# Finer interleaving of the convolution steps with the heads of the output projection, and the last weight load as one DMA

## The edit

`conv1` is split into three steps (own rows, halo rows, rows beside), `conv2` into two (own rows, halo rows). In group i the transpose and these five steps of group i-1 stand behind heads 0 to 5, one behind each; in the last group all are one head sooner, so that the transpose comes ahead of head 0. The second convolution of group i-1 is thus always done in group i. The last load of `wout_w`, before in two halves with a semaphore each, is one DMA. The number of matmuls and the bytes loaded are the same. The diff:

```diff
--- before.py
+++ after.py
@@ -78,8 +78,6 @@
     else:
         ORDER += [("w_k", _h)] + _wv[:_a] + [("w_q", _h)] + _wv[_a:_b] + [("w_v", _h)] + _wv[_b:]
 OUT_P_AT = [0, 4, 12, 28]
-CONV2_AT, TRANSPOSE_AT, CONV1_AT = 0, 1, 4
-LATE_CONV2_AT = 6
 AHEAD = {max(2 * k - 1, 0): k for k in range(WOP)}
 for _i in range(GROUPS):
     if _i in AHEAD:
@@ -382,7 +380,6 @@
         s_c2 = sem("conv2_ready")
         s_fin = sem("result_ready")
         s_st = [sem(f"result_stored{k}") for k in range(2)]
-        s_last_half = sem("first_columns_of_last_load")
 
         block = ctx.enter_context(nc.Block())
         mm = nc.tensor.matmul
@@ -513,12 +510,7 @@
                 k = n % len(out_ring)
                 last = lying[k][1] if n < len(out_ring) else PLACE["wout_w", n - len(out_ring)]
                 sp.wait_ge(s_used, last + 1)
-                if n < WOW - 1:
-                    sp.dma_start(out_ring[k][:, :], a["wout_w"][n]).then_inc(s_out_slot[k], 16)
-                    return
-                half = OSLOT // 2
-                sp.dma_start(out_ring[k][:, 0:half], a["wout_w"][n][:, 0:half]).then_inc(s_last_half, 16)
-                sp.dma_start(out_ring[k][:, half:], a["wout_w"][n][:, half:]).then_inc(s_out_slot[k], 16)
+                sp.dma_start(out_ring[k][:, :], a["wout_w"][n]).then_inc(s_out_slot[k], 16)
 
             def out_p_load(k):
 
@@ -897,14 +889,9 @@
 
                 n = i * H + h
                 k = n % len(out_ring)
-                if n < WOW - 1:
-                    pe.wait_ge(s_out_slot[k], 16 * (n // len(out_ring) + 1))
-                else:
-                    pe.wait_ge(s_last_half, 16)
+                pe.wait_ge(s_out_slot[k], 16 * (n // len(out_ring) + 1))
                 w = out_ring[k]
                 for j in range(GC):
-                    if n == WOW - 1 and j == GC // 2:
-                        pe.wait_ge(s_out_slot[k], 16 * (n // len(out_ring) + 1))
                     ins = mm(banks[B_OW[i % 2]][WT * j:WT * j + WT, 0:OCOLS], wfT[:, (h % 2) * 4 + h // 2, :],
                              w[:, OCOLS * j:OCOLS * j + OCOLS], start=h == 0, stop=h == H - 1)
                 ins.then_inc(s_used, 1)
@@ -919,22 +906,32 @@
                     ins = transpose(banks[B_OT][0:rows, k * P:k * P + P], wf_st[:, i % 2, k * P:k * P + rows], ident[:, :])
                 ins.then_inc(s_oT, 1)
 
-            def conv1(i):
-
-
-                part = conv1_part(i)
-                at = whole(part)
-                n = at[3]
-                o = banks[B_C1][:, 0:2 * n * RB].rearrange("p (h k) -> p h k", h=2)
+            def conv1_bank(i):
+                return banks[B_C1][:, 0:2 * conv1_part(i)[2] * RB].rearrange("p (h k) -> p h k", h=2)
+
+            def conv1_own_rows(i):
+
+                if i == 0:
+                    pe.wait_ge(s_tmain, 1)
+                    pe.wait_ge(s_tside, 1)
+                    pe.wait_ge(s_cpad, 1)
                 pe.wait_ge(s_ya, i + 1)
                 if i > 0:
                     pe.wait_ge(s_z, i)
                 for k in range(3):
-                    mm(o, toep[:, 0, k, :], flat(columns(y_sb, *at, k - 1)), start=k == 0, stop=False)
+                    mm(conv1_bank(i), toep[:, 0, k, :], flat(columns(y_sb, *whole(conv1_part(i)), k - 1)), start=k == 0, stop=False)
+
+            def conv1_halo_rows(i):
+
                 pe.wait_ge(s_hyv, i + 1)
                 for k, shift in ((3, -1), (4, 1)):
-                    ins = mm(o, toep[:, 0, k, :], flat(columns(halo_y, *at, shift)), start=False, stop=k == 4)
+                    ins = mm(conv1_bank(i), toep[:, 0, k, :], flat(columns(halo_y, *whole(conv1_part(i)), shift)), start=False, stop=k == 4)
                 ins.then_inc(s_c1, 1)
+
+            def conv1_beside(i):
+
+                at = whole(conv1_part(i))
+                n = at[3]
                 if i > 0:
                     pe.wait_ge(s_hza, i)
                 for k, src, shift in [(k, y_sb, k - 1) for k in range(3)] + [(3, halo_y, -1), (4, halo_y, 1)]:
@@ -943,17 +940,22 @@
                                  windows(src, at, shift)[g], start=k == 0, stop=k == 4)
                 ins.then_inc(s_c1x, 1)
 
-            def conv2(i):
+            def conv2_bank(i):
+                return banks[B_C2][:, 0:2 * conv2_part(i)[2] * RB].rearrange("p (h k) -> p h k", h=2)
+
+            def conv2_own_rows(i):
 
                 pe.wait_ge(s_z, i + 1)
                 if i >= 2:
                     pe.wait_ge(s_fin, finished(i - 1))
-                at = whole(conv2_part(i))
-                o = banks[B_C2][:, 0:2 * at[3] * RB].rearrange("p (h k) -> p h k", h=2)
                 for kw in range(3):
-                    mm(o, toep[:, 1, kw, :], flat(columns(z_sb, *at, kw - 1)), start=kw == 0, stop=False)
+                    mm(conv2_bank(i), toep[:, 1, kw, :], flat(columns(z_sb, *whole(conv2_part(i)), kw - 1)), start=kw == 0, stop=False)
+
+            def conv2_halo_rows(i):
+
                 pe.wait_ge(s_hzv, i + 1)
-                mm(o, toep[0:96, 1, 3, :], flat(columns(halo_z, *at, 0, slice(0, 96))), start=False, stop=True).then_inc(s_c2, 1)
+                mm(conv2_bank(i), toep[0:96, 1, 3, :], flat(columns(halo_z, *whole(conv2_part(i)), 0, slice(0, 96))),
+                   start=False, stop=True).then_inc(s_c2, 1)
 
             def last_conv2():
 
@@ -975,23 +977,30 @@
                     patch_output(AHEAD[i])
                 if i == 0:
                     pe.wait_ge(s_wfT, 1)
+
+                sooner = 1 if i == GROUPS - 1 else 0
+                if sooner:
+                    window_out_transpose(i - 1)
                 for h in range(H):
                     window_out_head(i, h)
-
-                    if 2 < i < GROUPS - 1 and h == CONV2_AT:
-                        conv2(i - 2)
-                    if i > 0 and h == TRANSPOSE_AT:
+                    if i == 0:
+                        continue
+                    if h + sooner == 0:
                         window_out_transpose(i - 1)
-                    if i > 0 and h == CONV1_AT:
-                        if i == 1:
-                            pe.wait_ge(s_tmain, 1)
-                            pe.wait_ge(s_tside, 1)
-                            pe.wait_ge(s_cpad, 1)
-                        conv1(i - 1)
-                    if i >= GROUPS - 2 and h == LATE_CONV2_AT:
-                        conv2(i - 1)
+                    if h + sooner == 1:
+                        conv1_own_rows(i - 1)
+                    if h + sooner == 2:
+                        conv1_halo_rows(i - 1)
+                    if h + sooner == 3:
+                        conv1_beside(i - 1)
+                    if h + sooner == 4 and i > 1:
+                        conv2_own_rows(i - 1)
+                    if h + sooner == 5 and i > 1:
+                        conv2_halo_rows(i - 1)
             window_out_transpose(GROUPS - 1)
-            conv1(GROUPS - 1)
+            conv1_own_rows(GROUPS - 1)
+            conv1_halo_rows(GROUPS - 1)
+            conv1_beside(GROUPS - 1)
             last_conv2()
```

## What the kernel has to compute

```python
wf = jnp.einsum('...hnv,...hvd->...hnd', nds, wv)
wf = wf + _dwconv(wv, conv_w_w, conv_w_b, WN)
wf = _merge(wf) @ Wout_w                 # the window projection: 8 heads of 128 rows
wfeat = wfeat + wf                       # wfeat: the patch part, through Wout_p
out = wfeat.reshape(b, WN, WN, WS, WS, C).transpose(0, 5, 1, 3, 2, 4).reshape(b, C, SZ, SZ)
y = out + x
...
out = _conv2d_same(y, w1, b1)
out = jax.nn.relu(out)
out = _conv2d_same(out, w2, b2)
return out + y
```

## Where the time went without the edit

| what | value |
|---|---|
| time, median of 3 | 452.08 us (450.45 to 453.71) |
| the profiled execution: its time, span of its slowest core | 451.26 us, 449.5 us (core 4) |
| spans of the 8 cores | 441.2 to 449.5 us |
| PE, DVE, ACT busy | 380.4 us (85%), 227.8 us (51%), 147.3 us (33%) |
| HBM read | 136.49 MB; 306 GB/s over the span with what is written |
| chain of waits by engine | PE 43%, DMA 33%, DVE 20% |
| granted TensorE clock, core 4, mean | 0.920 |
| output heads (L908), 512 matmuls | 46.6 us busy; 18.3 us idle before them, released by the DMA of `out_ring` |

### Profiler output for the unedited kernel

The page is one execution under the profiler, slowest core; times in us unless marked ns, Lnnn a source line. Parts: engine busy times, 40 slices in busy tenths (PEclk is TensorE's granted clock), DMA queues, the critical chain, the costliest instruction groups (busy, mean ns, idle before and its releaser), DMA issues.

```text
span 449.5 us, 7990 instructions; the slowest of 8 cores (441.2 to 449.5 us)
## 1 busy us (share of the span) xinstructions
PE 380.4 (85%) x3258; PEld 262.9 (58%) x3258; DVE 227.8 (51%) x501; ACT 147.3 (33%) x416; POOL 46.4 (10%) x84
## 2 busy tenths in 40 slices
PE   1987895999899959999979879667969987997597
PEld 1873673676676827767657567364824743854154
DVE  2589945817739138175373392956082154071212
ACT  1266742116133131152321422226082063062022
POOL 7017000000000000000000003500220020023000
PEclk9995997799999986999969999959897999998779
DMA  8999999999999999999999999999999999999800
GB/s 184 320 333 337 311 334 321 333 321 324 329 337 319 328 319 344 328 324 324 342 328 312 331 336 331 314 337 331 337 325 332 327 326 331 336 320 311 256 28 24
DMA packets 35781, 138.07 MB, mean 307 GB/s; under 512 B 4048, under 2 KB 4736, under 8 KB 35232
## 3 DMA queue, kind: packets, MB, share of 16 engines
q1 hardware_dynamic: 35408, 136.85, 93.5%
q0 software_dynamic: 272, 0.69, 0.4%
q10 hardware_dynamic: 64, 0.02, 0.0%
HBM read 136.49 MB, written 1.05 MB: 306 GB/s over the span
## 4 chain that ended last, share of the span: by engine, by line
PE 43%; DMA 33%; DVE 20%; ACT 2%; issue 1%; SPq 0%; DVEq 0%; ACTq 0%
DMA ring<-in_w_k 17%; PE pb L681 16%; DMA out_ring<-in_wout_w 14%; PE pb L891 7%; DVE acc L1378 5%; PE pb L741 5%; PE pb L908 3%; PE pb L933 2%; DMA x_sb<-in_x 2%; PE pb L732 2%; PE pb L666 1%; DVE xc L1291 1%; DVE ring_lo L1328 1%; DVE xc L1274 1%; DVE out_p_lo L1402 1%
## 5 line engine op out<-in xcount | busy, mean ns | idle before, releaser
L741 PE MATMUL pb<-ring,xs 128*32 128x256 f32 x1024 | 68.2, 400 | 0.0
L908 PE MATMUL pb<-out_ring,wfT 128*32 128x320 f32 x512 | 46.6, 472 | 18.3 <-DMA out_ring<-in_wout_w 18.3
L1378 DVE SCALAR_TENSOR_TENSOR acc<-vT,consts,acc 128x528 f32<-128x528 f32 (+1 forms) x64 | 56.6, 884 | 1.7
L681 PE MATMUL pb<-fl_hi,w_hi 128*128 128x512 f32 (+1 forms) x176 | 44.6, 398 | 3.5 <-DVE o_sb L1395 2.3
L741 PEld LDWEIGHTS pb<-ring,xs 128*32 128x32 f32 x1024 | 29.7, 113 | 23.6 <-issue 8.8
L681 PE MATMUL pb<-fl_hi,ring_lo 128*128 128x512 f32 (+1 forms) x192 | 42.8, 365 | 0.0
L1366 DVE TENSOR_REDUCE st<-pb 80x4 f32<-80x512 f32 x8 | 5.5, 686 | 72.2 <-PE pb L712 72.2
L681 PEld LDWEIGHTS pb<-fl_hi,w_hi 128*128 128x128 f32 x176 | 31.7, 200 | 17.2 <-issue 7.4
L1328 DVE TENSOR_TENSOR ring_lo<-ring,w_hi 128x1024 fp32r<-128x1024 f32 x22 | 26.7, 1222 | 28.1 <-ACT w_hi L1027 28.1
L681 PE MATMUL pb<-fl_lo,w_hi 128*128 128x512 f32 (+1 forms) x176 | 39.1, 364 | 1.5 <-DVE fl_lo L1351 1.5
L681 PEld LDWEIGHTS pb<-fl_hi,ring_lo 128*128 128x128 f32 x192 | 34.2, 190 | 5.3
(11 more groups left out here) (211 smaller groups left out, 577.6 us busy)
## 6 DMA issues: line engine op xcount, KB each, us to landing
ring<-in_wv_w SPq DMA_DIRECT2D x128, 512.0 KB, 18.4
out_ring<-in_wout_w SPq DMA_DIRECT2D x63, 640.0 KB, 22.1
ring<-in_wqk_w SPq DMA_DIRECT2D x16, 512.0 KB, 19.0
ring<-in_w_k SPq DMA_DIRECT2D x8, 512.0 KB, 17.3
ring<-in_w_q SPq DMA_DIRECT2D x8, 512.0 KB, 17.2
ring<-in_w_v SPq DMA_DIRECT2D x8, 512.0 KB, 16.3
out_p<-in_wout_p SPq DMA_DIRECT2D x4, 1024.0 KB, 16.3
x_sb<-in_x SPq DMA_DIRECT2D x4, 512.0 KB, 8.6
```

Of the source, the lines that this page charges most:

```text
L681: ins = mm(o, w[:, f * D:f * D + D], t[:, f, :].rearrange("p (g t) -> p g t", t=GT)[:, :, tok], start=k == 0 and f == 0, stop=k == 2 and f ...
L741: ins = mm(banks[B_WV][WT * j:WT * j + WT, 0:256], xs[:, q % (2 * PER_HEAD), :], w[:, 256 * j:256 * j + 256], start=q == 0, stop=q == WVW - 1)
L908: ins = mm(banks[B_OW[i % 2]][WT * j:WT * j + WT, 0:OCOLS], wfT[:, (h % 2) * 4 + h // 2, :], w[:, OCOLS * j:OCOLS * j + OCOLS], start=h == ...
L1378: done(v.scalar_tensor_tensor(out=fo, in0=fi, scalar=consts[:, DWP + t:DWP + t + 1], in1=fo, op0=ALU.mult, op1=ALU.add))
```

## Expected

The prediction took the weight-load stream to bound the output stage until the last group. About 4.3 us gained less 0.5 to 1 us made 3.5 us off 452.1, or 448.5 us, range 445.5 to 451.8.

## Measured

The kernel now needs 0.78% less time.

The kernel after took 448.56 us (median of 7 runs, 447.49 to 449.10) against 452.08 us (median of 7, 450.06 to 453.71): a ratio of 0.9922, 95% interval 0.9897 to 0.9948. In the profiled execution the spans of the cores went from 441.2 to 449.5 us to 442.3 to 445.8 us; the slowest is now core 3.

A forecast was written before the change was run, and what follows sets the result against it.

The forecast's parts named there:

- Steps moved in groups 1 to 6 vanish in waits: Output stage, groups 1 to 6: work moved between heads vanishes into TensorE's existing waits for loads; no time change.
- TensorE mostly waits for loads in this stage: Whole output stage: the DMA row stands at full until the last group, TensorE mostly waiting for the next 640 KB load.
- Head 7 starts 4 to 4.5 us sooner: Last group, slowest core: with both convolutions spread over earlier heads, head 7 starts at about 431.5 to 432, not 436.07.
- The tail costs 0.5 to 1 us more: Behind head 7: TensorE may idle beforehand, lowering the clock; possible loss 1 to 2 us, entered as 0.5 to 1.
- The single last load costs or gives less than 0.4 us: Last weight load, one DMA instead of two halves: gives up an early start of half a head, below 0.4 us.
- The way to a slower kernel: Last group: three 1 us waits for the transpose, VectorE, ScalarE, halo chain, tail at half clock; about 455 us; slower chance 0.08.

## Review

### Why the prediction was nearly right in its sum and not in its terms

The measured outcome is 0.78% less time (ratio 0.9922, interval 0.9897 to 0.9948), 448.56 us where 448.5 us was forecast. The main cause is the last group of image columns. TensorE takes its instructions in program order, and it used to run both convolutions of group 6 between head 4 and head 7, the last head of the output projection. Head 7 then started 3.5 us after its weights had landed, in the mean of the eight cores (428.7 to 432.2 us). With the convolutions split and moved ahead of head 5, it starts 0.1 us after the landing, in the mean. With the fine steps in the last group alone the kernel had a ratio of 0.9953 (0.9931 to 0.9975); with those in groups 1 to 6 alone 0.9992 (0.9970 to 1.0014). And with products of about 1 us, whose result nobody reads, put ahead of the last heads, head 7 stood 2.2 us behind its landed weights again and the gain was gone (0.9990, 0.9966 to 1.0015). The Trainium skill, on "TensorE: Matmul & The Clock Gate" (The mechanism), says that matmuls are strictly first in, first out. By that rule a head whose load is there stands behind a convolution, and the trace before agrees: on its slowest core both halves of the last load had landed by 433.2 us, and head 7 started at 436.07 us, behind the second convolution.

**Steps moved in groups 1 to 6 vanish in waits: right.** TensorE's wait for loads before the heads fell from 14.8 to 6.7 us in the mean of the cores, yet the last load landed no sooner (428.7 us before, 429.5 us after). The loads set the pace there: between 330 and 410 us the slowest core's DMA engines had a busy share of 1.00 in both traces, at 324 and 329 GB/s. That part of the change alone moved nothing measurable (0.9992). The forecast's picture that TensorE mostly waits for loads in this stage was too strong: in that stretch of the trace before it was busy 67 of 80 us.

**Head 7 starts 4 to 4.5 us sooner, at 431.5 to 432 us, because its data is there: the mechanism right, the size off.** The forecast took 431.5 us for the landing on core 4, the slowest before, from the issue of the first half of the last load (406.3 us) and a median of 25.2 us. But the second half, issued at 406.7 us, took 26.6 us and landed at 433.2 us. Head 7 ended 3.6 us after that, and in the trace after it ends 0.8 us after the landing on the slowest core: this core could win 2.8 us by the reordering, not 4 to 4.5 us. Head 7 ended 6.7 us sooner all the same, comparing the slowest core of each trace, as 3.9 us came from elsewhere: the last load landed at 433.2 us on the one and at 429.4 us on the other. That is no work of the change as far as the runs show, since in the mean of the cores the last load landed 0.75 us later. On core 4 before it was issued 2.9 us later and took 1.7 us longer than the mean of the cores; what made it late was not followed further.

**The tail costs 0.5 to 1 us more: right in the mean, wrong on the slowest core.** The tail is all that stands behind head 7. The forecast weighted a loss of 1 to 2 us by its likelihood. Three of eight cores had a loss: the tail grew by 1.8, 2.6 and 3.0 us there and by nothing on the other five, 0.9 us in the mean. On the slowest core the own-row products took 4.21 us instead of 2.20 us and the halo-row products 2.17 instead of 1.45 us: 2.7 of the 3.0 us. The granted clock of the tail was 0.74 there against 0.98 before, and 0.51 from 430.8 to 437.7 us, which is the lower of the two levels, 1.2 against 2.4 GHz. Before, TensorE ran heads and convolutions for 9.8 us without a pause ahead of the tail; now it waits 0.32 us and 0.80 us for loads just before it. In the tail it waits 0.49 us for ScalarE and 0.78 us for VectorE, as it did before. With short products whose result nobody reads placed in these waits, the own-row products took 2.20 us and the tail 12.7 to 12.8 us on all eight cores; with longer ones they took 2.20 us on all eight too. So the clock fell only where TensorE had its waits. That rests on one profiled execution of each kernel. The waits don't decide it alone: three of the five cores that kept the clock had the same waits, and the trace doesn't show what sets them apart. The Trainium skill, on "TensorE: Matmul & The Clock Gate" (What's actually happening), says that the clock is at half rate by default and that activity releases it. The trace before agrees: on core 4 TensorE waited for loads again and again up to 427.0 us and ran without a pause from then on, and the granted clock was 0.50 from 421.6 to 431.9 us and 1.00 from there to the tail.

**So the sum came out in part by luck.** On the slowest cores 6.7 us less 3.0 us gives 3.7 us; the forecast had 4.3 us less 0.5 to 1 us, 3.5 us. The reordering itself gave 2.8 us there and the tail took 3.0 us, so nearly nothing would have been left; the 3.7 us come from the last load, which had landed late on the slowest core before. In the mean of the cores the terms were 3.4 us between the landing and the end of head 7, less 0.75 us for data that landed later, less 0.9 us in the tail.

**The single last load costs or gives less than 0.4 us: not contradicted, and not resolved.** With the last load in two halves again the ratio was 0.9923 (0.9897 to 0.9950), but 0.4 us is 0.1% and the interval is wider than that.

**The way to a slower kernel, waits for the chain of transpose, VectorE and ScalarE: its first half did not come.** In the last group TensorE waits 0.5 us for ScalarE ahead of the transpose, and for nothing of this chain between heads 0 and 7, on any core. With the steps one head later in the last group the ratio was 0.9938 (0.9913 to 0.9962), and there was no wait of this chain between those heads. Its second half, the low clock in the tail, did come, on three cores. The 455 us that the forecast gives for this way doesn't follow from its terms: 452.1 less 4.3, plus three waits of 1 us, plus 1 to 2 us in the tail, is 452 to 453 us.

What stays open: what the low clock in the tail costs in the metric. With the small filler products the ratio was 0.9914 (0.9885 to 0.9944) against 0.9922 without them, in another session, which neither shows a gain nor excludes one of some tenths of a per cent. Two pairs of kernels in one session each point to about 1 us: 447.25 us with the last group alone (products in the tail slow on seven cores) against 446.30 us with the whole change and the last load in halves (slow on one); and 443.52 us with the steps one head later (slow on two) against 442.51 us with the small filler (on none). Each pair differs in other ways too, so this is a hint and no proof. Open too is whether the steps in groups 1 to 6 help the last group, by fewer slow tails or otherwise: each count of slow tails is from one profiled execution.

### What to carry to other kernels

Where an engine works in order on a stream of loads, work of the stage behind it is free between loads in the middle of the stream, as long as the loads set the pace, and costs its full length after the last load has landed. So look at the last group first: does the last consumer wait for its load? If not, the time from the landing to its start is what a reordering can win. Read the landing of that very load from the trace, of its last part if it comes in parts: here the median of earlier loads put it 1.7 us too early. Then ask what the engine does just before the tail, since work removed there may leave TensorE idle enough to enter the tail at half clock, as on three cores of eight here. And don't read a gain from the slowest cores of two profiled executions: here they gave 6.7 us for head 7 where the mean gave 2.6 us, and over all executions of the change with the last load in halves the slowest core stood as far above the mean of the cores as before (2.9 and 2.8 us), while that mean fell by 3.4 us.

### What the runs showed of the hardware that was not expected

The granted clock fell although no single wait of TensorE in the 4 us ahead of the tail was longer than 0.9 us, and it fell on some cores only. On the same program, in one execution, cores 3 and 4 had the same waits of 0.8 to 0.9, 0.49 and 0.78 us and were both busy 8.9 of the 10 us ahead of the tail, and the same products took 4.21 us on one and 2.20 us on the other. The waits of 0.49 and 0.78 us alone did not do it: the kernel before had them on all eight cores, behind 9.8 us without a pause on its slowest core, and the products took 2.20 us on all eight. With four short products (0.60 and 0.70 us for two of them) in the waits they took 2.20 us on all eight cores; with products of 1 us too, but those held head 7 back, and the whole gain was gone (ratio 0.9990, 0.9966 to 1.0015).

The second half of the split last load held the issuing engine for 4.9 to 6.8 us on the eight cores of the kernel before, where the first half, issued just ahead of it, took 0.33 to 0.56 us.
